# Four instead of two old value rows weighed by GpSimd in the last four steps of a recurrence

### Which function is being tuned?

```python
def rec_step(carry, inp):
    R, h = carry
    zt, kt, vt, bt = inp
    q_rec = jax.nn.softmax(h, axis=-1)
    v_old = jnp.einsum('bhij,bhj->bhi', R, kt)
    R = R + (bt * (vt - v_old))[..., :, None] * kt[..., None, :]
    h = zt + jnp.einsum('bhij,bhj->bhi', R, q_rec)
    return ((R, h), h)
```

### What does the change do?

From step 12 on GpSimd weighs the first four rows of the update, and VectorE one chunk of two rows less. `gram_old` grows to four rows; the scratch of the update is now the last 2 or 4 rows of `FOUR_ROWS`. The number of rows in the reading stays. TensorE adds the same rows in total, of them now four instead of two after the wait for GpSimd.

```diff
-        OLD_ROWS = FOUR_ROWS[:, 2:4, :]
-        gram_old = fast("gram_old", [P, 2, BOTH])
+        gram_old = fast("gram_old", [P, 4, BOTH])
...
         def old_chunks(t):
 
-            return 1 if t >= 3 else 0
+            return 2 if t >= 12 else 1 if t >= 3 else 0
...
         def old_read_chunks(t):
 
-            return 2 if t >= 8 else old_chunks(t)
+            return 2 if t >= 8 else 1 if t >= 3 else 0
...
                 pool.wait_ge(u_evac, n - 1)
                 wait(pool, old_summed, olds_before(t))
-                pool.tensor_tensor(OLD_ROWS[:, 0:n, :].rearrange("p t (r d) -> p t r d", d=DH),
+                pool.tensor_tensor(FOUR_ROWS[:, 4 - n:4, :].rearrange("p t (r d) -> p t r d", d=DH),
                                    UU[:, 0:n, :].rearrange("p t (r d) -> p t r d", d=DH),
...
-                for i in range(2 * old_chunks(t)):
+                n = 2 * old_chunks(t)
+                for i in range(n):
                     for half in range(2):
                         mm(ps[:, U_BANK + half, 0:HALF_ROW], ident[:, :],
-                           OLD_ROWS[:, i, HALF_ROW * half:HALF_ROW * half + HALF_ROW], start=False, stop=False)
+                           FOUR_ROWS[:, 4 - n + i, HALF_ROW * half:HALF_ROW * half + HALF_ROW], start=False, stop=False)
```

### What does the profiler show before the change?

The page is one execution under the profiler, slowest core; times in us unless marked ns, Lnnn a source line. Parts: engine busy times, 40 slices in busy tenths (PEclk is TensorE's granted clock), DMA queues, the critical chain, the costliest instruction groups (busy, mean ns, idle before and its releaser), DMA issues.

```text
span 937.8 us, 11078 instructions
## 1 busy us (share of the span) xinstructions
PE 796.5 (85%) x3744; PEld 480.2 (51%) x3744; DVE 741.6 (79%) x1142; ACT 300.4 (32%) x1010; POOL 572.9 (61%) x431
## 2 busy tenths in 40 slices
PE   4989999989998788889999988898978879777677
PEld 4967777764443344445455444454544435444355
DVE  2446777765553679779999899999999999979938
ACT  0135666655445434222321230302030200100354
POOL 2000122223345559989899899998989799672401
PEclk9998999999998587988889898998989989899788
DMA  9500000000000000000000000000000000000001
GB/s 154 89 1 1 2 2 1 1 1 2 1 1 0 1 0 0 1 1 1 1 0 1 0 1 0 1 0 1 1 1 0 1 0 1 1 0 1 0 1 34
DMA packets 17689, 7.08 MB, mean 8 GB/s; under 512 B 10109, under 2 KB 17479, under 8 KB 17639
## 3 DMA queue, kind: packets, MB, share of 16 engines
q1 hardware_dynamic: 10982, 3.95, 2.6%
q10 hardware_dynamic: 6400, 2.41, 1.7%
q0 software_dynamic: 256, 0.08, 0.2%
HBM read 5.64 MB, written 0.79 MB: 7 GB/s over the span
## 4 chain that ended last, share of the span: by engine, by line
DVE 29%; POOL 11%; PE 11%; issue 8%; ACT 3%; DVEq 0%; POOLq 0%; ACTq 0%
PE ps L880 10%; POOL prod L530 7%; DVE prod L1727 5%; DVE ps L1730 5%; DVE ps L1733 5%; DVE prod L1708 4%; POOL xn L557 4%; DVE ps L1687 2%; DVE over L1840 1%; DVE ksum L1677 1%; DVE QE L1740 1%; DVE prod L1715 1%; DVE half L1749 1%; DVE top L1739 1%; ACT hs L779 1%
## 5 line engine op out<-in xcount | busy, mean ns | idle before, releaser
L880 PE MATMUL ps<-prod,ident 128*128 128x384 f32 x728 | 280.3, 538 | 80.3 <-DVE prod L1708 70.8
L880 PEld LDWEIGHTS ps<-prod,ident 128*128 128x128 f32 x728 | 147.8, 210 | 210.3 <-issue 86.9
L530 POOL TENSOR_TENSOR prod<-keys 128x2304 f32<-128x2304 f32 (+2 forms) x45 | 203.3, 4531 | 1.2
L1708 DVE TENSOR_TENSOR prod<-values,ps 128x1536 f32<-128x1536 f32 (+1 forms) x96 | 153.8, 1611 | 12.3 <-ACT values L825 5.3
L538 POOL TENSOR_TENSOR prod<-keys,QE 128x1536 f32<-128x1536 f32 (+3 forms) x40 | 117.9, 2957 | 9.8 <-DVE ps L1730 9.7
L1687 DVE TENSOR_REDUCE ps<-prod 128x72 f32<-128x2304 f32 (+2 forms) x45 | 102.8, 2290 | 8.9 <-POOL prod L530 8.8
L880 PE MATMUL ps<-xn,ident 128*128 128x384 f32 x272 | 103.8, 534 | 1.7 <-POOL xn L557 1.7
L668 ACT ACTIVATE probs<-ps,negmax 128x192 f32<-128x192 f32 x192 | 78.1, 420 | 47.4 <-DVE negmax L1460 47.2
L880 PE MATMUL ps<-slowT,xT 64*128 64x486 f32 (+3 forms) x224 | 77.7, 604 | 15.0 <-ACT beta L750 15.0
L813 ACT ACTIVATE ps<-QE 128x384 f32<-128x384 f32 x15 | 7.4, 495 | 242.5 <-DVE QE L1740 242.5
L880 PEld LDWEIGHTS ps<-xn,ident 128*128 128x128 f32 x272 | 56.3, 210 | 51.6 <-issue 20.2
(11 more groups left out here) (231 smaller groups left out, 1316.4 us busy)
## 6 DMA issues: line engine op xcount, KB each, us to landing
pixels<-in_x_dram ACTq DMA_DIRECT2D x24, 64.0 KB, 8.5
pixels<-in_x_dram SPq DMA_DIRECT2D x24, 64.0 KB, 7.8
out_dram<-h SPq DMA_DIRECT2D x3, 192.0 KB, 2.3
W_raw<-in_L_ffn_W_dram SPq DMA_DIRECT2D x2, 256.0 KB, 9.0
h<-in_txt_dram ACTq DMA_DIRECT2D x2, 128.0 KB, 7.8
h<-in_txt_dram ACTq DMA_DIRECT2D x1, 256.0 KB, 13.0
W_sb<-in_L_ffn_W_dram SPq DMA_DIRECT2D x1, 256.0 KB, 11.2
tokW_raw<-in_L_tok_W_dram SPq DMA_DIRECT2D x1, 192.0 KB, 3.4
```

The costliest lines, as they stand in the source:

```text
L530: pool.tensor_tensor(GRAM_ROWS[m % 2][:, 0:n, :], KK[:, 3 * c:3 * c + n, :], by_unit(KK[:, t, :], n), ALU.mult).then_inc(gram_prod, 1)
L880: return pe.matmul(o, lhsT, rhs, start=start, stop=stop)
L1708: dve.tensor_tensor(by_width(SUM_ROWS[m % 3][:, 0:n, :]), by_width(UU[:, first:first + n, :]), over_width(weights[:, first:first + n, :]), ...
```

### What were the times without the change?

| | |
|---|---|
| Time, median of 3 | 939.65 us |
| Profiled execution | 939.87 us, span 937.8 us |
| VectorE busy | 741.6 us, 79% |
| GpSimd busy | 572.9 us, 61% |
| TensorE busy | 796.5 us, 85% |
| ScalarE busy | 300.4 us, 32% |
| VectorE weighing, 96 instructions (L1708) | 153.8 us, mean 1611 ns |
| GpSimd old reading, 13 instructions (L557) | 56.8 us, mean 4370 ns |
| Old reading starts in steps 12, 13, 14, 15 | 697.23, 750.68, 808.23, 869.68 us |

### What happened to the run time?

New time over old: 0.9954, so close to no change.

The changed kernel takes 936.15 us (median of 16 runs, 933.57 to 941.52) against 941.04 us before (16 runs beside them, 937.27 to 943.39). The ratio is 0.9954, 95% interval 0.994 to 0.9967: 0.46% or 4.3 us less by the ratio; the two medians lie 4.9 us apart. The profiled span goes from 937.8 to 933.6 us, VectorE's busy time from 741.6 to 734.7 us, GpSimd's from 572.9 to 583.9 us.

A forecast was written before the change was run, and what follows sets the result against it. The prediction took VectorE, with the GpSimd chain it starts, to bound the recurrence in the last four steps. Saving 6.6 us less 0.4 us for GpSimd's tight coefficient product gave -6.2 us: 933.5 us, range 931.5 to 937.

The forecast's parts named there:

- the case that had been given 25%: Whole kernel: time within 0.5% of before, chance 0.25.
- The main cause: Steps 12 to 15: one two-row product less on VectorE, 4 x 1.66 = 6.6 us, all ahead of GpSimd's release.
- the release: Scaled old coefficients from VectorE release idle GpSimd for the old reading; VectorE's savings before it move GpSimd's chain too.
- GpSimd's longer product: Update product, 2.78 to 5.37 us, 2.6 us more per step, off the path before idle 7.28 us in step 14.
- The rival on the other side: GpSimd's 2.6 us per step falls on the path: +3.8 us, 943.5 us; slower by over 0.5% given 0.05.
- what one product is worth: VectorE's two-row product in steps 12 to 15: 1.66 us each, 6.6 us for four.
- GpSimd's last coefficient product in step 12: Tight spot before VectorE's sum: margin about nil in step 13, perhaps negative in step 12; 0.4 us taken off.
- TensorE's pace: Update's sum not late: four more matmul pairs under 3 us at present pace, VectorE's last product 6.65 us earlier.

### Why was the prediction right, and where its terms were off?

Forecast were 933.5 us, 6.2 us less than before, and a 70% chance of more than 0.5% faster. Measured were 936.15 us and a ratio of 0.9954: the direction and the range (931.5 to 937 us) held, the gain was 4.3 us and fell a little short of 0.5%, the case that had been given 25%. That the time lay in the range owes something to luck: taken once more, the same kernel had a median of 938.24 us over 12 runs, outside it, at a ratio of 0.9962 (0.9937 to 0.9988). The forecast gain of 6.2 us was too large, and three of its terms show where.

**The main cause was named rightly.** In steps 12 to 15 VectorE weighs two value rows less, and that time lay ahead of the scaled coefficients that release GpSimd's old reading and, through it, the next step. With nobody doing that weighing and GpSimd's work as before, the time between the starts of the old readings of steps 11 and 15 fell from 221.43 to 215.39 us; in the changed kernel it is 217.99 us, 3.4 us less than before. In step 15 the forecast had the release wrong: in the kernel before TensorE's sum of the update, not VectorE's coefficients, released the old reading (its 11.21 us of idle time end with TensorE), and as that sum moved forward too, step 15 gained 1.69 us and not 1.46.

**GpSimd's longer product is off the path, as forecast.** It went from 2.78 to 5.37 us in each step. Made longer alone, with VectorE's work left as it was, it left the four steps at 221.57 us for 221.43 and the whole at a ratio of 0.9989 (0.9966 to 1.0011). The rival on the other side, GpSimd's 2.6 us on the path in each step and 943.5 us in all, fell. GpSimd's work could also have slowed VectorE down: the Trainium skill (SBUF — State Buffer, section "SBUF: two separate sides") describes a port pair that a GpSimd instruction and a VectorE instruction with two inputs in SBUF exclude each other from. Here VectorE's products in the recurrence read one factor from PSUM and keep their length while GpSimd runs (1.75 us at 779.54 in the changed kernel, inside GpSimd's 5.37 us from 777.86 on), and the trace agrees with the page at one spot, told in the last section.

**First size that was off: what one product is worth.** The forecast took 1.66 us, the start-to-start time of a product in a full stream, 6.6 us in four steps. It is 1.46 us. With the product between them two groups of coefficient sums stand 6.65 us apart, without it 5.19 us (796.59 to 801.78 in the changed kernel). The product's neighbours overlapped it a little at either side; without it the next group, whose first instruction waits for the sum before to be finished, starts 0.10 us after that sum's end. Four products make 5.8 us, and 6.0 us with step 15's release.

**Second: GpSimd's last coefficient product in step 12.** The forecast saw that it would be tight there and took off 0.4 us, half of what it cost. VectorE waits 0.72 us for it, and step 12 gets 0.64 us shorter where 1.45 were to be had: 0.81 us. With that short product put ahead of a 5.1 us one in GpSimd's queue, step 12 came to 47.53 us, as without GpSimd's longer product. In steps 13 and 14 there is no such wait, as forecast; the product ends at 745.77 us for a sum that starts at 746.08.

**Third, a term that was not in the sum at all: TensorE's clock.** The forecast treated TensorE's pace as fixed, and of its sums it asked only whether that of the update would be late. But ahead of the softmax of step 14 VectorE waited for TensorE in the kernel before already, 1.19 us, so TensorE was on the path there. In the changed kernel the granted clock is 0.5 (1.2 GHz) for some 3.5 us ahead of the softmax of step 14, after TensorE had stood idle for 2.2 us; eight matmuls take 4.54 instead of 2.85 us and VectorE waits 1.7 us longer. It was there in all three traces that have the changed kernel's step 13 without filling, and in none of the four other traces (kernel before, VectorE's product left out, GpSimd's made longer, kernel before filled), although the idle time is the same 2.2 us in those that were not filled. With small matmuls in the idle time the clock stayed at 1.0 and step 14 went from 57.8 to 56.1 us; in the kernel before the same matmuls changed nothing. The Trainium skill (TensorE: Matmul & The Clock Gate, Part 1) says that the number of slow matmuls of a kernel is run-variable, as the gate runs free of the kernel's start. The traces agree in part: the same idle stretch is followed by either level, but within one kernel the outcome came again. Why the changed kernel falls on the wrong side is not settled.

The sum then stands: -6.04 us with the product left out, + 0.81 in step 12, + 1.67 in step 14 and + 0.13 in step 15, where VectorE waits 3.10 instead of 2.96 us for TensorE ahead of the softmax: -3.4 us, as read from the starts of the old readings. The rest of the 4.2 us between the two profiled spans lies outside: 0.3 us ahead of step 12, where the kernels are the same, and 0.4 us from the old reading of step 15 to the end (68.12 and 67.68 us).

**The whole is noisier than the part.** The final stage took 67.0 to 67.8 us in six traces and 71.3 and 73.9 us in two, without any difference in its code, with TensorE's granted clock at 0.5 for up to 20 us in the two; and the start of step 11's old reading lay between 647.9 and 652.5 us. Three kernels that were 1 to 3 us shorter in the recurrence than the changed one had medians 3 to 4 us above its 936.15; these differences can account for that, but it is shown for single traces only and not for the medians. Whether the moment at which the recurrence ends picks the clock of the final stage, so that a part of a gain is given back in some runs, stays open; no run held that moment fixed.

### What carries over to other kernels?

Before moving work to an idle engine, follow its queue to the next result that someone waits for: a gap of 4.6 us ahead of one result did not prevent a wait of 0.7 us for a short product queued just before that gap. What an instruction is worth on the path is the change in distance of its neighbours, not its own length, and is smaller where it filled the gap before a dependent one. Measure such small moves by distances between marks in the trace, which repeat to 0.1 us, and read the granted clock beside them before believing or doubting the time of the whole.

### What did the runs show of the hardware that was not expected?

Ahead of one and the same softmax, TensorE's granted clock fell to 0.5 after 2.2 us of idleness in all three traces of the changed kernel and its variant with two products swapped, and stayed at 1.0 after the same 2.2 us in the three of other kernels. It can also stay low under full load: in one trace 16 us on end, with TensorE busy 4.00 of every 4.00 us and the granted clock at 0.50.

Small matmuls can keep the clock up: with 1.28 us of them put into that idle time, at no cost in the wait, the granted clock stayed at 1.0 in the one place where it had fallen. No other amount was tried.

A VectorE product of 128x21 elements with both factors in SBUF took 4.75 us, in the changed kernel, beside GpSimd's 5.36 us:

```profile
865.92 5.36 POOL L556 TENSOR_TENSOR xn<-values,coef_old 128x3072 f32<-128x3072 f32 x1 [9.48 <-DVE coef_old L1798]
...
866.57 4.75 DVE L1749 TENSOR_TENSOR half<-sum,rstd 128x21 f32<-128x21 f32 x1
```

It ends at 871.32 us, 0.04 us after GpSimd's (871.28). It stands on the chain that ends last in both kernels. In the eight traces it starts 0.27 to 0.66 us after GpSimd's product and takes 5.13 to 4.75 us, the longer the earlier it starts, and always ends within 0.05 us of GpSimd's end; the same product over 3 elements, later in the kernel before and with GpSimd idle, took 0.16 us. So it waits for GpSimd's product to end. That the port is what it waits for no run shows by itself; it fits the exclusive port pair of the Trainium skill's page SBUF — State Buffer, section "SBUF: two separate sides".

On length: GpSimd took 2.78 us for the two rows that VectorE weighs in 1.74 us, 1.6 times VectorE's time, and 5.37 us for four. The Trainium skill (GPSIMD Engine Reference, section 3.1) has 1.96 for an addition of two SBUF tensors; for these products with a broadcast factor the measurement decides.
